# A shared expert in two halves: chunk by chunk with down products summed in PSUM, and an earlier place for the weight splits

### What does this kernel compute?

```python
T, C, FS, K = 2048, 512, 1408, 4
x = x + layernorm(attention(layernorm(x)))
xf = rms_norm(layernorm(x)) * w_norm
...                                             # routed experts: out[t] = sum over K of weight * y
sh = (silu(xf @ sw_gate) * (xf @ sw_up)) @ sw_down
out = out + sigmoid(xf @ w_shared_gate) * sh
x = x + layernorm(inp + out)
```

### What does the change do?

In `shared_expert` VectorE splits the next tile's gate and up weights at the beginning of a tile, ahead of the product of silu and up of the second chunk, and the clearing of earlier stages' semaphores stands in GpSimd's stream of this stage. In `finish_tokens` the order of the loops is turned round: all 11 tiles of chunk 2, then all of chunk 3. The down products of a chunk are summed in PSUM over the 11 tiles and added to `acc` once per chunk. Weights are loaded and split in every step (22 times rather than 11); VectorE makes the rests instead of GpSimd; gate and up weights of step n+2 are loaded and split in step n, down weights apart from them. Tiles of chunk 2 are finished once their sum is in.

```diff
 # shared_expert, VectorE
             def tile(f, b, last=False):
                 for c in range(NC):
                     following = (f, c + 1) if c < NC - 1 else None if last else (f + 1, 0)
+                    if c == 0 and not last:
+                        split_weights(1 - b, f + 1, slice(0, 2))
                     if following:
                         hidden_full(*following)
                     accumulate(f, c, range(0, QT // 2))
                     if following:
                         hidden_lo(*following)
                     accumulate(f, c, range(QT // 2, QT))
-                    if not last:
-                        split_weights(1 - b, f + 1, slice(2 * c, 2 + c))
+                    if c == 1 and not last:
+                        split_weights(1 - b, f + 1, slice(2, 3))
 # shared_expert, GpSimd, after the last scatter
+            for stage in done_with:
+                stage.clear()
             pool.sem_inc(all_scattered, 1)
 # finish_tokens
-    ready_at = {**{t: s + 1 for s, t in adds_at.items() if t < AT0},
-                **{AT0 + j: N - NC + j // QT for j in range(TILES)}}
+    ready_at = {t: max(s + 1, ((t - AT0) // QT + 1) * NFS - 1) for s, t in adds_at.items()}
 # SyncE
-            def load_weights(f):
-                if f >= 2:
-                    sp.wait_ge(w_split, 3 * (f - 1))
-                for place, array in zip(raw[f % 2], shared_tile(sw_gate, sw_up, sw_down, f * P)):
-                    sp.dma_start(place[:], array).then_inc(w_in[f % 2], 16)
+            def load_gate_up(n):
+                if n >= 2:
+                    sp.wait_ge(gu_split, 2 * (n - 1))
+                for place, array in list(zip(raw[n % 2], shared_tile(sw_gate, sw_up, sw_down, n % NFS * P)))[0:2]:
+                    sp.dma_start(place[:], array).then_inc(gu_in[n % 2], 16)
+
+            def load_down(n):
+                if n >= 2:
+                    sp.wait_ge(d_split, n - 1)
+                sp.dma_start(raw[n % 2][2][:], shared_tile(sw_gate, sw_up, sw_down, n % NFS * P)[2])\
+                    .then_inc(d_in[n % 2], 16)
...
             for n in range(N + 2):
-                if n % NC == 1 and n // NC + 2 < NFS:
-                    load_weights(n // NC + 2)
+                if n + 2 < N:
+                    load_gate_up(n + 2)
+                if 1 <= n and n + 1 < N:
+                    load_down(n + 1)
                 while k < NT and ready_at[turn[k]] + 2 <= n:
                     store(k)
                     k += 1
 # GpSimd: weights_lo and its calls are removed
 # TensorE
             def down(n):
+                c, f = divmod(n, NFS)
                 pe.wait_ge(hid_split, n + 1)
...
                 for t in range(QT):
-                    if n:
-                        pe.wait_ge(down_used, (n - 1) * QT + t + 1)
+                    if f == 0 and c:
+                        pe.wait_ge(down_used, (c - 1) * QT + t + 1)
                     for part, (of_w, of_h) in enumerate(PRODUCTS):
...
-                                         start=(part == 0), stop=(part == 2))
-                    last.then_inc(down_ready, 1)
+                                         start=(f == 0 and part == 0), stop=(f == NFS - 1 and part == 2))
+                    last.then_inc(down_done, 1)
 # ScalarE
             for n in range(N):
                 hidden(n)
-                if n // NC + 1 < NFS:
-                    weights_hi(n // NC + 1, (slice(0, 2), slice(2, 3))[n % NC])
+                down_hi(n)
+                if n + 2 < N:
+                    gate_up_hi(n + 2)
                 while k < NT and ready_at[turn[k]] < n:
                     centre(k)
                     k += 1
 # VectorE
             for n in range(N):
+                down_lo(n)
+                if n + 2 < N:
+                    gate_up_lo(n + 2)
                 if n + 1 < N:
                     hidden_full(n + 1)
-                accumulate(n, range(0, QT // 2))
-                if n + 1 < N:
                     hidden_lo(n + 1)
-                accumulate(n, range(QT // 2, QT))
                 if n in adds_at:
                     add_experts(adds_at[n], range(K))
+                if n % NFS == NFS - 1:
+                    accumulate(n // NFS)
                 while done < k and ready_at[turn[done]] + 1 < n:
                     result(done)
                     done += 1
                 while k < NT and ready_at[turn[k]] == n:
                     moments(k)
                     k += 1
```

More of the change, by code:

```diff
@@ L1227, in shared_tile, with shared_expert @@
             sw_up.rearrange("(k p) f -> p k f", p=P)[:, :, ds(col, P)], sw_down[ds(col, P), :])
-def shared_expert(nc, signals, sw_gate, sw_up, sw_down, raw, first_split, gp, up, ids_dram, y_dram, xfT, places,
+def shared_expert(nc, signals, done_with, sw_gate, sw_up, sw_down, raw, first_split, gp, up, ids_dram, y_dram, xfT, places,
                   shared_gate, acc, tables, tokens_dram, ids, ids_first, xg_first):
@@ L1702, in finish_tokens @@
     adds_at = {1 + t * (N - 4) // (NT - 1): t for t in range(NT)}
-    assert len(adds_at) == NT and max(adds_at) < N - NC
-    ready_at = {**{t: s + 1 for s, t in adds_at.items() if t < AT0},
-                **{AT0 + j: N - NC + j // QT for j in range(TILES)}}
+    assert len(adds_at) == NT
+    ready_at = {t: max(s + 1, ((t - AT0) // QT + 1) * NFS - 1) for s, t in adds_at.items()}
     turn = sorted(range(NT), key=lambda t: (ready_at[t], t))
@@ L1725, in finish_tokens @@
         turned, x_hi, x_split = m.sem("g_turned"), m.sem("g_x_hi"), m.sem("g_x_split")
-        w_in = [m.sem(f"g_w_in{b}") for b in range(2)]
-        w_hi, w_split = m.sem("g_w_hi"), m.sem("g_w_split")
+        gu_in, d_in = ([m.sem(f"g_{w}_in{b}") for b in range(2)] for w in ("gu", "wd"))
+        gu_hi, gu_split, d_hi, d_split = (m.sem(f"g_{w}") for w in ("gu_hi", "gu_split", "wd_hi", "wd_split"))
         gu_ready, silu_done, hid_done = m.sem("g_gu_ready"), m.sem("g_silu_done"), m.sem("g_hid_done")
         hid_hi, hid_split = m.sem("g_hid_hi"), m.sem("g_hid_split")
-        down_ready, down_used = m.sem("g_down_ready"), m.sem("g_down_used")
+        down_done, down_used = m.sem("g_down_done"), m.sem("g_down_used")
         y_in, y_added = [m.sem(f"g_y_in{b}") for b in range(YB)], m.sem("g_y_added")
@@ L1758, in _ @@
                 load_tokens(j)
-            load_weights(0)
+            load_gate_up(0)
+            load_gate_up(1)
             for j in range(XB, TILES):
                 load_tokens(j)
-            load_weights(1)
+            load_down(0)
+            load_down(1)
             k = 0
             for n in range(N + 2):
-                if n % NC == 1 and n // NC + 2 < NFS:
-                    load_weights(n // NC + 2)
+                if n + 2 < N:
+                    load_gate_up(n + 2)
+                if 1 <= n and n + 1 < N:
+                    load_down(n + 1)
                 while k < NT and ready_at[turn[k]] + 2 <= n:
@@ L1786, in gather @@
                         .then_inc(y_in[t % YB], 16)
[L1788 to L1792, removed]
             def deviation(k):
@@ L1798, in deviation @@
                 pool.tensor_tensor(rstd[:, t:t + 1], veps[:, t:t + 1], neg_half[:], ALU.pow).then_inc(rstd_ready, 1)
-            weights_lo(0, slice(0, 3))
             t = k = 0
             for n in range(N):
-                if n // NC + 1 < NFS:
-                    weights_lo(n // NC + 1, (slice(0, 2), slice(2, 3))[n % NC])
                 while k < NT and ready_at[turn[k]] < n:
@@ L1828, in gate_and_up @@
             def gate_and_up(n):
-                f, c = divmod(n, NC)
+                c, f = divmod(n, NFS)
                 if f == 0:
                     pe.wait_ge(x_split, QT * (c + 1))
-                if c == 0:
-                    pe.wait_ge(w_split, 3 * f + 2)
+                pe.wait_ge(gu_split, 2 * n + 2)
                 if n >= 2:
                     pe.wait_ge(hid_done, n - 1)
-                gate_and_up_products(pe, xT, c, split[f % 2][0:2], (gp[:, n % 2], up[:, n % 2])).then_inc(gu_ready, 1)
+                gate_and_up_products(pe, xT, c, split[n % 2][0:2], (gp[:, n % 2], up[:, n % 2])).then_inc(gu_ready, 1)
             def down(n):
+                c, f = divmod(n, NFS)
                 pe.wait_ge(hid_split, n + 1)
-                if n % NC == 0:
-                    pe.wait_ge(w_split, 3 * (n // NC) + 3)
+                pe.wait_ge(d_split, n + 1)
                 for t in range(QT):
-                    if n:
-                        pe.wait_ge(down_used, (n - 1) * QT + t + 1)
+                    if f == 0 and c:
+                        pe.wait_ge(down_used, (c - 1) * QT + t + 1)
                     for part, (of_w, of_h) in enumerate(PRODUCTS):
-                        last = pe.matmul(dp[:, t], hid[:, n % 2, of_h, t * P:(t + 1) * P], split[n // NC % 2][2][:, of_w],
-                                         start=(part == 0), stop=(part == 2))
-                    last.then_inc(down_ready, 1)
```

(36 more changed lines are left out.)

### What does the profiler show before the change?

How to read it: one execution, slowest core, us unless ns; L and a number is a source line. 1 busy time by engine, 2 the same in 40 slices (tenths; PEclk the granted TensorE clock), 3 DMA queues, 4 the chain that set the end, 5 groups by cost and what they waited for, 6 DMA issues and landing times. The chain is left out here.

```text
span 1855.8 us, 26470 instructions
## 1 busy us (share of the span) xinstructions
PE 1613.3 (87%) x8793; PEld 1179.6 (64%) x8794; DVE 1186.8 (64%) x2041; ACT 853.0 (46%) x1670; POOL 1007.5 (54%) x660
## 2 busy tenths in 40 slices
PE   6996888898899898688478888799999999898895
PEld 5775544444444444245456666699999999776674
DVE  7876887787677775076654444645555454368887
ACT  5663345565555556434222221466666666432222
POOL 2432156757847948543457100576767677365652
PEclk9998889999999999888588888999999999999998
DMA  4545421151140000242111112577777767254451
GB/s 173 181 152 168 99 49 44 25 127 30 31 101 24 15 21 7 72 129 90 58 41 35 34 34 76 186 239 245 228 242 227 253 228 241 98 176 142 141 155 46
DMA packets 140070, 216.43 MB, mean 117 GB/s; under 512 B 13832, under 2 KB 77576, under 8 KB 139976
## 3 DMA queue, kind: packets, MB, share of 16 engines
q1 hardware_dynamic: 118808, 159.23, 29.4%
q0 software_dynamic: 12288, 33.60, 5.6%
q10 hardware_dynamic: 8896, 22.62, 3.2%
HBM read 168.68 MB, written 46.74 MB: 116 GB/s over the span
## 5 line engine op out<-in xcount | busy, mean ns | idle before, releaser
L745 ACT ACTIVATE probs<-ring 128x512 f32<-128x512 f32 (+3 forms) x640 | 304.1, 540 | 258.9 <-PE ring L693 248.8
L784 DVE TENSOR_REDUCE tops<-ring 128x1 f32<-128x512 f32 (+3 forms) x640 | 348.2, 602 | 105.8 <-PE ring L677 103.8
L656 POOL TENSOR_TENSOR sums<-sums,probs 128x2048 f32<-128x2048 f32 (+3 forms) x91 | 345.9, 3802 | 39.8 <-ACT probs L745 29.0
L693 PE MATMUL ring<-q_stack,k_stack 114*128 114x512 f32 (+1 forms) x480 | 182.8, 400 | 14.8 <-DVE tops L784 9.0
L677 PE MATMUL ring<-k_stack,q_stack 112*128 112x512 f32 (+2 forms) x480 | 175.4, 389 | 17.6 <-DVE tops L784 15.8
L693 PEld LDWEIGHTS ring<-q_stack,k_stack 114*128 114x128 f32 x480 | 90.3, 192 | 125.5 <-ACT probs L745 50.5
L704 PE MATMUL pv<-probs,v 128*32 128x512 f32 (+3 forms) x1280 | 156.6, 562 | 3.8 <-ACT probs L745 3.3
L1551 PE MATMUL e_gu<-e_xgT,e_wg 128*128 128x256 f32 (+1 forms) x1152 | 152.1, 281 | 6.3 <-POOL e_wu L1516 6.3
L1516 POOL TENSOR_TENSOR e_wu<-e_wu_raw,e_wu 128x704 fp32r<-128x704 f32 x64 | 108.0, 1708 | 90.6 <-ACT e_wu L1593 90.5
L1551 PE MATMUL e_gu<-e_xgT,e_wu 128*128 128x256 f32 (+1 forms) x1152 | 150.4, 280 | 0.0
L1551 PEld LDWEIGHTS e_gu<-e_xgT,e_wg 128*128 128x128 f32 (+1 forms) x1152 | 144.5, 181 | 9.3 <-issue 6.5
(11 more groups left out here) (207 smaller groups left out, 3072.0 us busy)
## 6 DMA issues: line engine op xcount, KB each, us to landing
e_wg_raw<-in_w_gate SPq DMA_DIRECT2D x32, 704.0 KB, 4.4
e_wu_raw<-in_w_up SPq DMA_DIRECT2D x32, 704.0 KB, 5.8
y_scratch<-e_y ACTq DMA_DIRECT2D x32, 512.0 KB, 6.2
e_wd_raw<-in_w_down SPq DMA_DIRECT2D x31, 512.0 KB, 4.9
k_stack<-k_scratch SPq DMA_DIRECT2D x42, 256.0 KB
q_stack<-q_scratch SPq DMA_DIRECT2D x36, 256.0 KB, 4.8
q_scratch<-a_hilo SPq DMA_DIRECT2D x32, 256.0 KB, 2.4
k_scratch<-a_hilo SPq DMA_DIRECT2D x32, 256.0 KB, 2.4
```

The costliest lines, as they stand in the source:

```text
L656: pool.tensor_tensor(sums[:, :, q0:QC], so_far[:, :, q0:QC], probs[s % PROBS][:, :, q0:QC], ALU.add)\
L693: pe.matmul(out[:, q0:QC], kst[g % 2][kt // QT][0:S_ROWS, j, kt % QT * P:(kt % QT + 1) * P], qst[qc][0:S_ROWS, j, q0:QC], start=True, stop ...
L745: act.activation(probs[s % PROBS][:, j, q0:QC], ring[bank_of["scores", s, j]][:, q0:QC], ACT.Exp, scale=scale).then_inc(exp_done, 1)
L784: dve.tensor_reduce(tops[:, blocks[b][0] % 2, qt, j, kc:kc + 1], ring[bank_of["max", n]][:, 0:w], AX.X, ALU.max).then_inc(max_done, 1)
```

### What were the times without the change?

| what | value |
|---|---|
| median of three runs | 1865.35 us |
| profiled execution, its own time | 1857.58 us |
| span of its trace | 1855.8 us |
| TensorE, VectorE, ScalarE, GpSimd busy | 1613.3, 1186.8, 853.0, 1007.5 us |
| `shared_expert`, 950 to 1168 us: TensorE busy, granted clock | 187.06 of 218.00 us, 0.91 |
| median matmul of `s_u` (gate and up weights' stage, 264 matmuls) | 394 ns |
| `finish_tokens`, steps, 1629.5 to 1836.5 us: TensorE, VectorE busy | 188.5, 170.5 of 207.0 us |
| `finish_tokens`, tail, 1836.5 to 1855.8 us: VectorE, TensorE busy | 14.79, 0.21 of 19.30 us |

### What did the forecast say?

TensorE, waiting for VectorE's split, bounds the first half; VectorE's step, with loads now on the path, the second. Terms -47 + 30 - 7 = -24, taken as about -21 for slower landing: 1844 us, range 1812 to 1873.

### Faster or slower?

Change in run time: -1.2%.

The changed kernel takes 1841.35 us (median of four runs, 1836.86 to 1848.48) against 1863.76 us before (four runs): a ratio of 0.9884, 95% interval 0.9849 to 0.9919, so 22.4 us (1.2%) faster. The profiled execution took 1848.48 us, the longest of the four; 11 us of it lie ahead of the changed code (its first `s_g` matmul starts at 933.5 us, before at 922.3, in the four kernels of the experiments between 924.2 and 930.0), where the code does not differ.

What follows compares the result with a forecast made beforehand.

Steps and rivals of the forecast that it cites:

- First half: Shared expert's first half: splitting at the tile's beginning ends TensorE's waits for VectorE's split; 47 us of 57 counted as gain.
- Steps of the second half: Second half's 22 steps: 151 us for twelve following a store plus 86 for ten others, 237 against 207 before.
- The forecast step after a store: Second half: load issued after the result's store, 4.0 us landing, then casts, splits, additions and result: 13.4 us.
- a small gain: Second half, VectorE: four accumulations fewer (2 x 1.40 us), three splits more (3 x 0.69), four additions 3.10 instead of up to 5.55.
- Tail: After the second half's steps: four tiles to finish rather than eight, some 7 us less.
- The step that failed: Second half: without GpSimd's splits, VectorE's four expert additions should take 3.10 instead of up to 5.55 us.
- queued stores and gathers: Second half's loads: queued stores and gathers may slow their landing, moving the sum from -24 to about -21 us.
- The slower outcome: Second half: stores and gathers share queues, loads take 8 us, twelve steps 17 to 18 each: about 1880 us; slower 0.19.

### Why was the prediction right, and where its terms were off?

The change made the kernel 22.4 us faster (1863.76 to 1841.35 us); 21 us had been forecast. Main cause of the gain: in the shared expert's first half TensorE no longer waits for VectorE's split of the next weights. With that reordering alone the kernel took 1811.75 us, 52.1 us less than the 1863.87 us timed beside it. Main cause of what is given back: in the second half the weight loads are issued behind a store that waits for a result, on the step's path. With the second half alone the kernel took 1893.15 us, 29.3 us more; with only the stores of the changed kernel put one step later it took 1794.79 us.

- First half, forecast -47 us, taken from 57: 32 us of waits and 25 us of slow matmuls after them; no reason was given for the 10 us taken off. Right in mechanism, 4 to 5 us too small. From first to last down product the stage fell from 225.0 to 174.0 us. With the reordering alone, the idle time before the gate matmuls fell from 39.0 to 6.5 us (32.5), their busy time from 86.5 to 69.6 us (16.9) and that of the up matmuls from 66.5 to 65.2 us (1.3): together 50.7. The 25 us came from the difference of mean durations, times 264, but neighbouring matmuls overlap: 264 of 490 ns would be 129 us, and they kept TensorE busy for 86.5. The granted clock went from 0.91 to 1.00 between those down products: the pauses had cost clock as well as time. Of its two levels, 1.2 and 2.4 GHz, TensorE now has the upper one throughout that stretch.
- Steps of the second half, forecast +30 us (237 against 207). Right: 233.7 against 207.0, +26.7. The forecast step after a store was 13.4 us; seven such steps with additions and a result took 12.2 to 14.1 us from result to result, 12.9 on average. Its composition was also right: the result's end, 0.9 us to the up load's issue, 3.3 to the cast (4.0 assumed), then splits, product and additions. GpSimd's splits gone, the additions took 3.11 us each time. The prediction called the rest of the new order "a small gain", and that was too little: with the stores put one step later, so that the loads left the path, the 22 steps took 187.7 us, 19.3 less than before.
- Tail, forecast -7 us, as four tiles are finished after the last product rather than eight: 19.3 to 12.2 us, -7.1.
- Missing term: the stretch ahead of the first step of the second half, which the sum took as unchanged. It grew from 10.9 to 20.9 us. Before, GpSimd issued its first gather 11 us after the first step had begun (1640.68 us), behind its splits. With the splits removed it issues the first 0.7 us after the first token load, and 12 gathers of 256 KB, one every 1.25 us, run beside the token loads, which then land in a median of 8.0 us rather than 3.7. With the gathers held until the tokens were transposed, that was 4.5 us and the stretch 13.2 us. The step that failed is the one that counted GpSimd's removed splits only as relief for VectorE; they had also held the gathers back.
- The 3 us added for "queued stores and gathers" had the right thought in the wrong place: within the steps the up load landed sooner than assumed (3.4 against 4.0 us); ahead of them it did not.

The slower outcome that the prediction allowed for, loads of 8 us within the steps, did not come: they landed in 3.4 us. Its price was added up too low, too: twelve steps of 17 to 18 us beside 86 us for the others give 1884 to 1906 us by the prediction's other terms, not 1880.

The terms as the changed kernel's trace has them give -51 + 27 - 7 + 10 = -21 us. That the forecast total came out within 2 us is partly luck: the first half gave 4 us more than forecast, the steps cost 3 us less, and the missing term took 10 us back.

Shown by runs: the split's place, the order of store and load, the gathers beside the token loads. Only read from traces: the tail, and that the additions are faster (a mean of 751 ns against 1112) because GpSimd no longer subtracts beside them. In the trace of before, the three groups of four additions without a split of GpSimd beside them took 3.1 us, and the 13 with one took 4.0 to 6.7 us.

### What carries over to other kernels?

Where one engine issues loads and stores in program order, as SyncE does here, a store's wait for its result is also the next load's wait: compare when the load's buffer came free with when it was issued. Here moving the stores behind the next loads, with the same work and traffic, was worth 46.6 us, twice the net gain of the change. The Trainium skill's page "Perfetto Trace Analysis" (section "DMA Optimizations") advises giving inputs and outputs separate issuing engines, above all in loops. No run here shows that, as separate engines were not tried; the reordering on one engine already took ScalarE's wait for loads from 103.3 to 8.0 us.

And when work is taken off an engine, ask what that work held back: GpSimd without its splits sent 3 MB of gathers into the token loads. Holding them until the tokens were transposed brought the kernel from 1841.35 to 1834.57 us.

### What did the hardware show that was not expected?

Ahead of the second half's first step, 12 gathers ran beside eight token loads and eight weight loads. The DMA share there was 0.95 at 340 GB/s, against 0.90 at 308 GB/s before: the DMA engines had been nearly full already, so more bytes in the stretch meant a longer stretch. Median landings of 256 KB rose from 3.7 to 8.0 us (tokens) and from 4.4 to 9.5 us (up weights), though the gathers were issued by GpSimd and the loads by SyncE. The Trainium skill's page "DMA: Bandwidth & Descriptors" (section "Issuing engines are not separate DMA queues") says that DMAs of all issuing engines run on the same 16 DMA engines and interleave; the trace agrees, with token loads landing in 8.0 us beside the gathers against 4.5 once these were held.

A pause of 3.19 us of TensorE cost more than itself: before the change, after eight of ten such pauses in the first half the next 12 matmuls took 4.6 to 5.5 us rather than 3.1. The granted clock was 0.50 in a window of one of the slow groups (5.48 us) and 1.00 in that of a fast one.
